# The gates of the last expert layer spread over the partitions by DMAs instead of by TensorE and ScalarE

### What does this kernel compute?

```python
t = xf * jax.lax.rsqrt(jnp.mean(xf * xf, axis=-1, keepdims=True) + EPS) * scale
g = t @ gate_w.T + gate_b
vals, idx = jax.lax.top_k(g, K)
w = jax.nn.softmax(vals, axis=-1) / K
full_w = jnp.zeros((T, E), jnp.float32).at[jnp.arange(T)[:, None], idx].set(w)
h = jnp.einsum('th,ehf->tef', t, w1) + b1
h = _swiglu(h)
y = jnp.einsum('tei,eih->teh', h, w2) + b2
out = jnp.einsum('teh,te->th', y, full_w) * K
return x + out.astype(x.dtype).reshape(Bx, Sx, Hx)
```

### What does the change do?

The turned gates are copied from PSUM into one SBUF tile of 16 rows (`score_rows`), and for each pair SyncE issues four DMAs, each of which reads one row of it (one partition, 2,368 bytes) once for every one of 128 or 64 partitions and writes it into `gate_bc`. `gate_bc` holds two pairs. The broadcast products and ScalarE's copies go. The products that add the output bias move behind the first unit of the second pair. Beside it: the residual is scaled in one pass, in place, by ScalarE (factor 1 + rstd), and GpSimd's addition goes; one of three copies that repeat the features of the second attention moves to VectorE, and the load of the Exp table behind the other two; in the first attention two roundings of weights on VectorE move between later steps, with TensorE's waits set to match; a bias addition on GpSimd moves behind a weight step.

```diff
-        (gate_bc,) = placed(r_att_w, ("gate_bc", [P, 4, TOKENS], F32))
+        (gate_bc,) = placed(r_att_w, ("gate_bc", [P, 2 * UNITS, TOKENS], F32))
 ...
+            def pair_gates_in(p):
+
+                for u, rows, expert in ((0, slice(0, P), 0), (1, slice(0, P), 1), (2, slice(0, REST), 0), (2, slice(REST, P), 1)):
+                    row = score_rows[2 * p + expert:2 * p + expert + 1, :]
+                    count = rows.stop - rows.start
+                    every = row.unsqueeze(1).broadcast_to([1, count, TOKENS])
+                    sp.dma_start(gate_bc[rows, UNITS * (p % 2) + u, :], every).then_inc(gate_in[p % 2], 16)
+
+            sp.wait_ge(gt_rows, 2)
+            pair_gates_in(0)
+            pair_gates_in(1)
             for p in range(RING, PAIRS + 1):
                 if p < PAIRS:
                     sp.wait_ge(lin_done, UNITS * (p - RING + 1))
                     pair_up_in(p)
+                sp.wait_ge(hid1_ready, UNITS * (p - 2))
+                pair_gates_in(p - 1)
                 if p > RING:
                     sp.wait_ge(down1_done, UNITS * (p - RING))
                     pair_down_in(p - 1)
 ...
-            pool.wait_ge(y_ready, TILES)
-            pool.wait_ge(gt_lo, 2)
-            pool.tensor_tensor(h[:], h[:], y[:], ALU.add).then_inc(h_biased, 1)
 ...
-            def broadcast_gate(p, expert, hf):
-
-                if p or expert or hf:
-                    pe.wait_ge(bc_ready, p * 4 + 2 * expert + hf)
-
-                pick = cut(cm_hi, MULT_AT, "pick") if p == 0 else pair_weights(p)[:, 0, UP1_N - 2:UP1_N]
-                mm(ps[:, 7, 0:HALF], pick[:, expert:expert + 1].broadcast_to([P, P]), gate_t[:, hf * HALF:(hf + 1) * HALF],
-                   True, True).then_inc(bc_done, 1)
 ...
-                up1_unit(p, UNITS + u, 5, lin_done, between)
-                if unit == 1:
-                    turn_gates()
-                elif unit == 2:
-                    broadcast_gate(p, 1, 0)
+                up1_unit(p, UNITS + u, 5, lin_done, turn_gates if unit == 1 else None)
+                if unit == UNITS:
+                    pe.wait_ge(gt_lo, 2)
                     open_sums(0)
                     open_sums(1)
-                    broadcast_gate(p, 1, 1)
-                elif u < 2 and unit:
-                    broadcast_gate(p, u, 1)
 ...
-                for k in range(3):
+                for k in range(layer, 3):
                     copy(*three_times(k)).then_inc(s["x_thrice"], 1)
 ...
-                act.activation(y[:, t, :], h[:, t, :], ACT.Identity, bias=shift[:, t:t + 1], scale=rstd[:, t:t + 1]).then_inc(y_ready, 1)
+                act.activation(h[:, t, :], h[:, t, :], ACT.Identity, bias=shift[:, t:t + 1], scale=spread2[:, t:t + 1]).then_inc(y_ready, 1)
 ...
+                copy(score_rows[:, 0:4 * P], ps[0:EXPERTS1, 0, 0:4 * P]).then_inc(gt_rows, 1)
+                copy(score_rows[:, 4 * P:], ps[0:EXPERTS1, 1, 0:LAST]).then_inc(gt_rows, 1)
+
+            def gates_hi():
                 copy(gate_t[0:EXPERTS1, 0:4 * P], ps[0:EXPERTS1, 0, 0:4 * P]).then_inc(gt_hi, 1)
                 copy(gate_t[0:EXPERTS1, 4 * P:], ps[0:EXPERTS1, 1, 0:LAST]).then_inc(gt_hi, 1)
-
-            def keep_gate(p, expert, hf):
-                act.wait_ge(bc_done, p * 4 + 2 * expert + hf + 1)
-                cols, mix = slice(hf * HALF, (hf + 1) * HALF), slice(expert * REST, (expert + 1) * REST)
-                if hf == 0 and p:
-                    act.wait_ge(hid1_ready, p * UNITS - (2 - expert))
-                copy(gate_bc[:, expert, cols], ps[:, 7, 0:HALF])
-                copy(gate_bc[mix, 2 + p % 2, cols], ps[mix, 7, 0:HALF]).then_inc(bc_ready, 1)
 ...
             def weigh(unit):
                 p, u = divmod(unit, UNITS)
-                dve.wait_ge(bc_ready, p * 4 + (2 if u == 0 else 4))
-                tt(hid1[:, unit % 2, :], prod[:], gate_bc[:, (0, 1, 2 + p % 2)[u], :], mult).then_inc(hid1_ready, 1)
+                if u == 0:
+                    dve.wait_ge(gate_in[p % 2], 64 * (p // 2 + 1))
+                tt(hid1[:, unit % 2, :], prod[:], gate_bc[:, UNITS * (p % 2) + u, :], mult).then_inc(hid1_ready, 1)
 ...
             find_gates()
             first_glu(1)
+            hidden(0)
             gates_lo()
-            hidden(0)
             weigh(0)
```

More of the change, by code:

```diff
@@ L226, in vit_tower @@
         (a1_raw,) = placed(r_att_raw, ("a1_raw", [P, ATT1_N], F32))
-        (y,) = placed(r_att_raw, ("y", [P, TILES, EMBED], F32))
         (a0,) = placed(r_att_w, ("a0", [P, 2, ATT0_N], F32R))
@@ L353, in vit_tower @@
         up1_lo, down1_lo = sem("up1_lo"), sem("down1_lo")
-        glu_done, lin_done, bc_done, bc_ready, glu_ready, lin_read, lin_ready, act1_ready, prod_ready, hid1_ready, hid1_hi_ready, hid1_lo_ready, down1_done = (
-            sem(s) for s in ("glu_done", "lin_done", "bc_done", "bc_ready", "glu_ready", "lin_read", "lin_ready", "act1_ready",
+        glu_done, lin_done, gt_rows, glu_ready, lin_read, lin_ready, act1_ready, prod_ready, hid1_ready, hid1_hi_ready, hid1_lo_ready, down1_done = (
+            sem(s) for s in ("glu_done", "lin_done", "gt_rows", "glu_ready", "lin_read", "lin_ready", "act1_ready",
                              "prod_ready", "hid1_ready", "hid1_hi_ready", "hid1_lo_ready", "down1_done"))
@@ L358, in vit_tower @@
         result_ready = sem("result_ready")
+        gate_in = [sem(f"gate_in{i}") for i in range(2)]
         block = ctx.enter_context(nc.Block())
@@ L542, in _ @@
             power(2)
-            bias_rows(2, cut(cl, LATE_AT, "bproj1"))
             keys_rest()
@@ L551, in _ @@
             pool.wait_ge(A[1]["v_done"], IMAGES // 2)
+            bias_rows(2, cut(cl, LATE_AT, "bproj1"))
             pair_up_rounded(2)
@@ L668, in attention @@
                 if layer == 0:
-                    pe.wait_ge(att_lo_ready, 3)
+                    pe.wait_ge(att_lo_ready, 2)
                     make_values(0)
@@ L762, in attention @@
                 turn_outputs(3)
+                if layer == 0:
+                    pe.wait_ge(att_lo_ready, 3)
                 rows_product(w, (2 * chunk, 2 * chunk + EMBED), s["ot_lo"], s["proj_done"])
@@ L912, in _ @@
                 up1_unit(p, u, 3, glu_done, (lambda: turn_scores(1, EXPERTS1, gate1_done)) if unit == 0 else None)
[L914 to L918, removed]
                 if unit:
                     pe.wait_ge(lin_read, unit)
-                between = (lambda: broadcast_gate(0, 0, 1)) if unit == 2 else None
-                up1_unit(p, UNITS + u, 5, lin_done, between)
-                if unit == 1:
-                    turn_gates()
-                elif unit == 2:
-                    broadcast_gate(p, 1, 0)
+                up1_unit(p, UNITS + u, 5, lin_done, turn_gates if unit == 1 else None)
+                if unit == UNITS:
+                    pe.wait_ge(gt_lo, 2)
                     open_sums(0)
                     open_sums(1)
-                    broadcast_gate(p, 1, 1)
-                elif u < 2 and unit:
-                    broadcast_gate(p, u, 1)
                 if unit >= UNITS:
@@ L979, in attention @@
                 s = A[layer]
-                load_table(ACT.Exp)
+                if layer == 0:
+                    load_table(ACT.Exp)
                 act.wait_ge(x_lo_ready, 4 * (2 * layer + 1))
-                for k in range(3):
+                for k in range(layer, 3):
                     copy(*three_times(k)).then_inc(s["x_thrice"], 1)
+                if layer:
+                    load_table(ACT.Exp)
                 for hf in range(2):
@@ L1070, in _ @@
             keep_rows(1, EXPERTS1)
-            act.wait_ge(shift_ready, 1)
+            act.wait_ge(shift_ready, 2)
             for t in range(TILES):
-                act.activation(y[:, t, :], h[:, t, :], ACT.Identity, bias=shift[:, t:t + 1], scale=rstd[:, t:t + 1]).then_inc(y_ready, 1)
+                act.activation(h[:, t, :], h[:, t, :], ACT.Identity, bias=shift[:, t:t + 1], scale=spread2[:, t:t + 1]).then_inc(y_ready, 1)
             act.wait_ge(lin_b1_ready, 1)
@@ L1128, in _ @@
             swish(1)
-            keep_gate(0, 0, 0)
-            keep_gate(0, 0, 1)
-            keep_gate(0, 1, 0)
+            gates_hi()
             linear(2)
-            keep_gate(0, 1, 1)
             swish(2)
@@ L1136, in _ @@
             for unit in range(UNITS, UNITS * PAIRS):
-                p, u = divmod(unit, UNITS)
-                if u < 2:
-                    keep_gate(p, u, 0)
                 hidden_hi(unit - 2)
@@ L1142, in _ @@
                 linear(unit)
-                if u < 2:
-                    keep_gate(p, u, 1)
             hidden_hi(UNITS * PAIRS - 2)
@@ L1229, in norm @@
                 row(4)
-                if stage == 3:
-                    dve.wait_ge(rstd_ready, len(PARTS) * (stage + 1))
-                    dve.scalar_tensor_tensor(out=shift[:], in0=mean, scalar=-1.0, in1=rstd[:], op0=mult, op1=mult).then_inc(shift_ready, 1)
             def feature_lo(stage):
```

(15 more changed lines are left out.)

### What did one profiled run look like?

One profiled execution on the slowest core, in us unless ns is written; L12 is line 12 of the kernel. 1 busy time (PEld: TensorE's weight loads), 2 busy tenths in 40 slices (PEclk: granted clock), 3 DMA queues, 4 the chain that ended last, 5 costly groups with the idle time before them and its releaser, 6 DMA issues.

```text
span 327.6 us, 6342 instructions
## 1 busy us (share of the span) xinstructions
PE 311.4 (95%) x2537; PEld 292.3 (89%) x2537; DVE 224.0 (68%) x479; ACT 157.4 (48%) x289; POOL 121.0 (37%) x135
## 2 busy tenths in 40 slices
PE   8989999989999999999799998869999999999995
PEld 7989988869999999997787797859999999999994
DVE  3778956687955875757545678575657777677665
ACT  5529922333222222206922223684685566757571
POOL 5061493735002925005651504034153837532000
PEclk9999999999999999999799999998999999999999
DMA  7999245011026060003217000031256171520001
GB/s 240 419 365 344 91 165 173 3 59 39 2 80 260 11 255 0 2 8 127 71 61 263 5 2 0 0 121 75 71 196 211 55 266 50 217 72 2 0 3 56
DMA packets 9101, 36.38 MB, mean 111 GB/s; under 512 B 928, under 2 KB 1648, under 8 KB 8432
## 3 DMA queue, kind: packets, MB, share of 16 engines
q1 hardware_dynamic: 5536, 21.03, 18.2%
q0 software_dynamic: 3536, 14.95, 12.8%
HBM read 35.52 MB, written 0.45 MB: 110 GB/s over the span
## 4 chain that ended last, share of the span: by engine, by line
PE 76%; DVE 11%; ACT 7%; issue 2%; DMA 1%; POOL 1%; SPq 0%; DVEq 0%; ACTq 0%
PE ps L577 73%; PE ps L710 2%; DMA w_raw<-in_w_embed 1%; DVE hid_lo L1160 1%; ACT gate_bc L966 1%; PE ps L741 1%; DVE hid L1160 1%; DVE prod L1555 1%; DVE stats L1172 1%; DVE n L1202 1%; ACT hid_hi L966 1%; DVE lin L1560 1%; DVE x_rest L1160 1%; POOL rstd L436 1%; DVE h L1160 1%
## 5 line engine op out<-in xcount | busy, mean ns | idle before, releaser
L459 POOL TENSOR_TENSOR f<-f_raw,f 128x386 fp32r<-128x386 f32 (+2 forms) x76 | 77.0, 1043 | 68.0 <-DMA f<-in_ffn 56.3
L577 PE MATMUL ps<-x_hi,f 128*128 128x296 f32 x288 | 65.0, 307 | 3.4 <-ACT act L1105 2.3
L577 PE MATMUL ps<-x_rest,f 128*128 128x296 f32 x288 | 63.0, 300 | 0.0
L1160 DVE TENSOR_TENSOR hid_lo<-hid,hid_hi 128x592 fp32r<-128x592 f32 (+1 forms) x49 | 41.6, 853 | 29.3 <-ACT hid_hi L966 28.5
L577 PE MATMUL ps<-f,hid_hi 128*128 128x192 f32 (+1 forms) x480 | 60.4, 268 | 0.5 <-DVE hid_lo L1160 0.3
L577 PEld LDWEIGHTS ps<-f,hid_hi 128*128 128x128 f32 (+1 forms) x480 | 56.6, 183 | 1.0 <-DVE hid_lo L1160 0.6
L577 PEld LDWEIGHTS ps<-x_hi,f 128*128 128x128 f32 x288 | 46.4, 192 | 4.6 <-issue 3.3
L577 PEld LDWEIGHTS ps<-x_rest,f 128*128 128x128 f32 x288 | 47.2, 190 | 0.0
L577 PE MATMUL ps<-x_lo,f 128*128 128x296 f32 x144 | 43.4, 301 | 0.0
L1060 ACT ACTIVATE hid<-ps,cl 128x592 f32<-128x592 f32 x24 | 18.2, 757 | 49.6 <-PE ps L577 48.7
L966 ACT ACTIVATE gate_bc<-ps 128x296 f32<-128x296 f32 x64 | 24.7, 412 | 23.6 <-PE ps L577 23.4
(11 more groups left out here) (167 smaller groups left out, 534.4 us busy)
## 6 DMA issues: line engine op xcount, KB each, us to landing
f_raw<-in_ffn SPq DMA_DIRECT2D x8, 769.0 KB, 4.2
f<-in_ffn POOLq DMA_DIRECT2D x8, 769.0 KB, 6.1
f_raw<-in_ffn SPq DMA_DIRECT2D x4, 1344.0 KB, 5.9
f<-in_ffn POOLq DMA_DIRECT2D x4, 1344.0 KB, 7.4
f_raw<-in_ffn SPq DMA_DIRECT2D x8, 288.0 KB, 5.6
f<-in_ffn POOLq DMA_DIRECT2D x8, 288.0 KB, 5.9
px_raw<-in_x SPq DMA_DIRECT2D x6, 296.0 KB, 5.4
a_raw<-in_att SPq DMA_DIRECT2D x1, 1152.0 KB, 8.5
```

Of the source, the lines that this page charges most:

```text
L459: last = pool.tensor_tensor(lo[:, at:to], raw[:, at:to], hi[:, at:to].bitcast(F32), ALU.subtract)
L577: return pe.matmul(o, lhs, rhs, start=start, stop=stop, skip_group_check=True)
L1160: return dve.tensor_tensor(o, a, b, op)
```

### What were the times without the change?

| | |
|---|---|
| median of three runs | 327.93 us |
| the profiled execution | 329.41 us, span 327.6 us |
| PE busy | 311.4 us, 95% |
| DVE busy | 224.0 us, 68% |
| ACT busy | 157.4 us, 48% |
| POOL busy | 121.0 us, 37% |
| DMA, mean over the span | 111 GB/s, 36.38 MB |
| chain of waits | PE 76%, DVE 11%, ACT 7% |

### What was predicted before the run?

The DMA queue, reading one SBUF row, was taken to set the end instead of TensorE: 214 + 278 + 13 + 13, called about 515 us; about 505 by the skill's rate. Forecast 510 us, range 318 to 560.

### Did it help?

New time over old: 1.506, so slower.

| | before | after |
|---|---|---|
| median | 327.74 us (327.45 to 329.45) | 494.32 us (493.34 to 495.44) |
| ratio, 95% interval | | 1.506, 1.500 to 1.511 |
| span of the profiled execution | 327.6 us | 492.0 us |
| PE busy | 311.4 us, 95% | 319.8 us, 65% |
| DMA, mean over the span | 111 GB/s | 89 GB/s |

The account below looks back on a forecast made before the run.

Parts of the forecast that it names:

- The decisive step: Gate DMAs in the last layer: one SBUF row might be served at a sixteenth of 419 GB/s, 26 GB/s; slower had 0.70.
- The start: Time before the last layer's gate DMAs: 214 us, with 0.6 us gained from the copies shared out earlier.
- The eight pairs: Gate DMAs of the last layer's eight expert pairs: 35 us a pair at 26 GB/s, 278 us in all.
- The weights: Weights of the five later pairs in the gates' DMA queue: 1.06 MB and 2.5 us each, some 13 us.
- The end: From the last pair's first weighing to the kernel's end: 13 us.
- The prediction's rival: Last layer's gates land within a pair's 13.8 us, the row read at over 66 GB/s: 321 us; chance of faster 0.27.
- 2.5 us won at the layer's start: Last layer's start: 2.5 us gained without eight copies of gates on ScalarE, less the bias products moved there.
- the 28 products: Gate broadcast products on TensorE in the last layer's steady stretch: 0.14 us each, removal gives 3.9 us.

### Why was the prediction right, and which of its terms were off?

**The cause.** The change made the kernel half as long again, 494.32 us for 327.74, because all 128 copies of a gate row are read from one SBUF partition, and sixteen DMA engines got no more than 27 GB/s from it. A pair's gates are 0.91 MB and take 33.5 us (the eight pairs' 268.1 us, from 209.3 to 477.4, divided by eight); TensorE needed 13.8 us for a pair before the change. With everything else of the change and the gates back on TensorE the kernel took 325.25 us. With as many DMAs and bytes read from all 128 partitions (the gates left out of the result) it took 318.08 us, with the same repeated reads from a row in DRAM 327.08 us. So it is the single source partition, not the SBUF as such, the repetition, or the number of DMAs.

**The decisive step was right, on thin ground.** The prediction had no row of such a transfer. It divided the best rate of the page, 419 GB/s, by the sixteen engines and said that one row might be served at a sixteenth of it, 26 GB/s. Measured: 27.3 GB/s. From the traces alone the sixteenth was a guess, and that it fell so close was luck; it is not that one engine did the work, since the sixteen were busy for 0.92 of the time. What holds them up is the place of the source. Four neighbouring partitions read by four engines gave 24 GB/s, four partitions 4 apart gave 98 with as many engines, and eight copies 16 apart gave 97 with eight engines. So neighbouring partitions share the limit. The Trainium skill's page "SBUF — State Buffer" (section "Door 1: The DMA port swizzle") puts such neighbours on one port; these runs agree with it.

**The sum.** Predicted: 214 us to the gates, 278 for the eight pairs, 13 for weights in the same queue, 13 to the end, called about 515 (the terms add up to 518), with 510 as the forecast. Measured in the span of 492.0 us: 209.3 to the gates, 268.1 for gates and weights, 14.6 to the end; a run without weights in that queue, 260.7 us for the gates, splits the 268.1 into 260.7 and 7.4.

- The start was mis-sized by 4.7 us. The prediction put it at 214 us, as before the change, and gave the shared copies 0.6 us without a row for it; the gates' copies on ScalarE start 4.8 us earlier after the change. Of these, some 1.6 us are not the change: in the profiled execution before it TensorE's granted clock was 0.94 from 150 to 180 us; with only the moved roundings, whose time can't be told from the kernel before, it was 1.00 there, and of the 1.8 us by which the copies then started earlier all but 0.2 arose behind that stretch's start. The other 3.2 us fit the times. With all that isn't about gates the time fell by 3.3 us (ratio 0.990, 0.985 to 0.995); with the shared copies alone it fell by 2.4 us (ratio 0.993, 0.990 to 0.995). In the second attention ScalarE's three repeated copies of 1.69 us each stood ahead of the values, one after another on the chain of waits, and TensorE waited for the last of them. The one-pass residual and the moved roundings gave nothing that can be measured.
- The eight pairs were 17 us too long, because 26.2 GB/s was taken for what is 27.3 to 27.9.
- The weights were 6 us too dear (a pair's are 1.08 MB where the prediction wrote 1.06, which changes nothing). With the raw weights moved to GpSimd's queue the gates took 7.4 us less (32.6 us a pair in place of 33.5), and the kernel took 487.45 us, in one run. That weights behind the gates cost less than their own 13 us would fit engines that move weights, bound for other partitions, while the others still wait for the row; no run shows this by itself.
- The end was right within 2 us; part of those may be TensorE's clock, granted at 0.58 of full speed from 478 to 488 us, after its waits.

**The other side.** The prediction's rival was gates that land within a pair, which needed over 66 GB/s, and 321 us. That branch is real, but only with another source: with the rows in DRAM the DMAs landed in 4.0 us, and yet the kernel took 327.08 us, no better than with TensorE's gates. The prediction had counted 2.5 us won at the layer's start; instead the first pair's gates, which nothing hides, held TensorE for 8.3 us, and it then ran at 0.50 of its clock. With the first pair's gates left on TensorE and the other seven pairs' read from DRAM the kernel took 320.69 us, ratio 0.978 (0.974 to 0.983) to the kernel before. The total is near the rival's 321 us, but it is made up otherwise: by the two ratios (0.978, and 0.990 with all gates on TensorE, on different chips) the gates' way gave about 3.8 us, near the 3.9 us that the prediction gave the 28 products; the rest is the start, worth 3.3 us where the prediction had 0.6. Where the DMAs read all 128 partitions, and so bring no usable gates, the kernel was 7.2 us faster than with the gates on TensorE; the prediction's terms for that, 3.9 and 2.5 us, add up to 6.4.

### What carries over to other kernels?

To spread one SBUF row over all partitions by DMA, price it by the source, not by the destination: bytes written divided by what the source's partitions give, here 27 GB/s for one partition and 24 for four neighbours, and set that beside the time that the consumer has. If it doesn't fit, put the row in DRAM first or keep copies on partitions that don't share the limit (here 4 or 16 apart), and let the first use, which has nothing to hide behind, go another way. When a profile shows DMA engines busy, read the bytes beside it: a share of 0.9 at 27 GB/s is waiting, not moving. And before a shift between two traces is put down to a change, compare the granted clock ahead of it: here some 1.6 of 4.8 us were the clock's.

### What did the runs show of the hardware?

- One SBUF partition was read by sixteen DMA engines at 27.3 GB/s (296 KB in 11.09 us, by the time that SyncE took to issue one more), while the engines counted as busy for 0.92 of the time (245 to 250 us). Four neighbouring partitions gave no more (24 GB/s with four engines).
- A row in DRAM that is read 128 times isn't slow in that way: 296 KB landed 4.0 us after issue at the median, against 2.6 us from 128 SBUF partitions.
- Unfinished DMAs in a queue held its issuer: an issue that took 0.57 us at first took up to 16.2 us on SyncE, and the weights behind it waited with it. Their 769 KB also landed later, 14.9 us after issue at the median where it was 4.2 in the kernel before.
- After 28 us in which it did next to nothing TensorE's granted clock stood at 0.50. After a later wait, with the clock at 0.57 from 314 to 320 us, two passes of 296 columns took 0.69 us instead of 0.43.
- The clock does not always fall after the same wait. TensorE waited 2.1 us ahead of the values of the second attention both in the kernel before and with only the roundings moved; from 150 to 180 us the granted clock was 0.94 in the one execution and 1.00 in the other.
